# Moving stores to SyncE, half a bias to TensorE, and earlier starts in a two-layer graph kernel

**Profile.** How to read it: one execution, slowest core, us unless ns; L and a number is a source line. 1 busy time by engine, 2 the same in 40 slices (tenths; PEclk the granted TensorE clock), 3 DMA queues, 4 the chain that set the end, 5 groups by cost and what they waited for, 6 DMA issues and landing times. The chain is left out here.

```text
span 1839.7 us, 21047 instructions
## 1 busy us (share of the span) xinstructions
PE 1059.5 (58%) x4207; PEld 853.2 (46%) x4207; DVE 1367.7 (74%) x2252; ACT 666.7 (36%) x1430; POOL 1199.6 (65%) x1301
## 2 busy tenths in 40 slices
PE   0111557667666776676667666622566666666663
PEld 0010335445444554454445544521566666666663
DVE  9468666776677667766776677654799999999897
ACT  0000135555555555555555555420122222222222
POOL 0002677777777777777777777617777777777750
PEclk9999997665665656666655666565555555555555
DMA  5564456445544554455445544533677777777773
GB/s 111 159 260 175 160 152 207 137 142 153 165 136 141 156 164 136 141 158 162 136 142 159 160 139 144 182 108 73 164 192 203 195 189 194 199 195 193 189 177 94
DMA packets 226118, 296.38 MB, mean 161 GB/s; under 512 B 146667, under 2 KB 146963, under 8 KB 225772
## 3 DMA queue, kind: packets, MB, share of 16 engines
q1 hardware_dynamic: 118847, 174.20, 30.3%
q0 software_dynamic: 42336, 54.31, 13.8%
q10 hardware_dynamic: 64788, 66.40, 11.0%
HBM read 157.73 MB, written 137.01 MB: 160 GB/s over the span
## 5 line engine op out<-in xcount | busy, mean ns | idle before, releaser
L655 POOL DMA_INDIRECT ring<-edge_pairs,pair_idx x392 | 377.8, 964 | 176.3 <-issue 117.9
L655 POOL DMA_INDIRECT ring<-xw_table,dst_idx x392 | 373.1, 952 | 156.9 <-issue 115.0
L659 POOL DMA_INDIRECT delta_table<-ring,row_idx x392 | 384.7, 981 | 131.6 <-issue 114.2
L1046 PE MATMUL wide<-feats,w 96*128 96x512 f32 x196 | 192.0, 1081 | 267.7 <-DVE feats L1344 267.7
L787 ACT ACTIVATE wide<-pair_tile,xneg 128x64 f32<-128x64 f32 x720 | 178.3, 299 | 211.5 <-DVE xneg L1359 205.7
L1111 PE MATMUL wide<-pair_tile 128*128 128x64 f32 x800 | 177.2, 423 | 118.3 <-DVE pair_tile L1547 118.3
L1111 PEld LDWEIGHTS wide<-pair_tile 128*128 128x128 f32 x800 | 172.5, 332 | 124.0 <-DVE pair_tile L1547 124.0
L1111 PE MATMUL feat_banks<-pair_tile 128*128 128x64 f32 x768 | 170.1, 423 | 103.2 <-DVE pair_tile L1547 103.2
L1053 PEld LDWEIGHTS p_rows<-w,hidden_ring 128*128 128x128 f32 x784 | 193.0, 330 | 50.6 <-issue 50.6
L1111 PEld LDWEIGHTS feat_banks<-pair_tile 128*128 128x128 f32 x768 | 165.6, 332 | 107.7 <-DVE pair_tile L1547 107.7
L1046 PEld LDWEIGHTS wide<-feats,w 96*128 96x128 f32 x196 | 46.0, 292 | 352.9 <-DVE feats L1344 352.9
(11 more groups left out here) (251 smaller groups left out, 1709.6 us busy)
## 6 DMA issues: line engine op xcount, KB each, us to landing
delta_table<-c_tile SPq DMA_DIRECT2D x49, 512.0 KB, 2.7
pair_tile<-delta_table SPq DMA_DIRECT2D x49, 512.0 KB, 5.7
x_table<-pair_tile ACTq DMA_DIRECT2D x49, 512.0 KB, 4.6
pair_tile<-x_table SPq DMA_DIRECT2D x49, 512.0 KB
pair_tile<-in_x SPq DMA_DIRECT2D x48, 512.0 KB, 4.5
xw_table<-pair_tile SPq DMA_DIRECT2D x44, 512.0 KB, 2.8
pair_tile<-edge_rows SPq DMA_DIRECT2D x441, 32.5 KB
edge_rows<-ring POOLq DMA_DIRECT2D x49, 260.0 KB
```

Of the source, the lines that this page charges most:

```text
L655: pool.indirect_dma_start(out=target, out_offset=None, in_=table, in_offset=bass.IndirectOffsetOnAxis(ap=at, axis=0)).then_inc(ready, 16)
L659: pool.indirect_dma_start(out=table, in_=source, in_offset=None, out_offset=bass.IndirectOffsetOnAxis(ap=at, axis=0)).then_inc(ready, 16)
L1046: pe.matmul(hid_p, w1[:], feats[n][:], start=True, stop=True).then_inc(hid_psum, 1)
```

**Starting point.**

| what | value |
|---|---|
| median of 3 runs | 1846.34 us (1842.25 to 1854.24) |
| the profiled execution's own time | 1841.47 us |
| its span in the profile | 1839.7 us |
| busy: TensorE, VectorE, ScalarE, GpSimd | 58%, 74%, 36%, 65% |

**Reference program.**

```python
def layer0(x, row, edge_attr, u, W1, b1, W2, b2):
    s = segment_sum(edge_attr, row); m = segment_max(edge_attr, row)   # 0 where no edge
    mean = s / maximum(count(row), 1)
    h = relu(concat([s, m, mean, u[0]]) @ W1 + b1)
    return h @ W2 + b2

def layer1(x, row, col, W, b):
    return relu(segment_sum(x[col], row) @ W.T + b)

x = layernorm(x + layer0(x, src, edge_attr, ...))
x = layernorm(x + layer1(x, src, dst, W, b))
```

**Modification.**

- Six groups of layer 0 are gathered before the first scatter instead of four; afterwards GpSimd is four ahead as before.
- In the sort, ScalarE copies only the upper key of each pair out of PSUM; VectorE reads the lower keys from PSUM.
- Between the layers, VectorE starts the first remaining tile when x1 of the tile before is computed; the wait for its store stands before x1 is written again. Two values are loaded earlier by SyncE and ScalarE.
- In layer 1 SyncE issues the stores of the sorted rows and, after each store has landed, the window loads of the tile one before; a tile whose rows are not all stored by then is loaded in a second loop.
- In layer 1 the bias of a tile's lower half enters PSUM as a product of a row of ones with a row of biases, onto which the 8 sums are accumulated; ScalarE's relu reads this half from PSUM. The upper half is added by VectorE as before.

```diff
+EARLY = 6
+SOON = 2
...
-            sp.wait_ge(need_ready, 1)
-            for t in range(STEPS):
+            def l1_keep(s):
+                sp.wait_ge(l1_gathered[s % RN], 16 * STEP_CHUNKS * (s // RN + 1))
+                sp.wait_ge(coded, s + 1)
+                if s >= 1:
+                    sp.wait_ge(rows_out, 16 * s)
+                sp.dma_start(edge_rows[s * STEP_ROWS:(s + 1) * STEP_ROWS, :].rearrange("(n p t) w -> p n (t w)", n=PER, p=P),
+                             near[s % RN].rearrange("p n t w -> p n (t w)")).then_inc(rows_out, 16)
+
+            def l1_loads(t):
                 if t >= 2:
                     sp.wait_ge(g_psum, 2 * (t - 1))
-                stored = sp.value_load(need[0:1, t:t + 1], min_val=16, max_val=16 * STEPS)
-                sp.wait_ge(rows_out, stored)
-                sp.sem_inc(sp_stands, 1)
                 for first in range(0, SP_WINDOWS, BATCH):
...
+            sp.wait_ge(need_ready, 2)
+            for s in range(STEPS):
+                l1_keep(s)
+                t = s + 1 - SOON
+                if t >= 0:
+                    sp.wait_ge(rows_out, 16 * (s + 1))
+                    later = sp.value_load(behind[0:1, t:t + 1], min_val=0, max_val=1)
+                    with sp.If(later < 1):
+                        l1_loads(t)
+                    with sp.Else():
+                        sp.sem_inc(sp_stands, 1)
...
+            sp.wait_ge(rows_out, 16 * STEPS)
+            for t in range(STEPS):
+                later = sp.value_load(behind[0:1, t:t + 1], min_val=0, max_val=1)
+                with sp.If(later > 0):
+                    l1_loads(t)
...
             pool.wait_ge(idx_kept, 1)
-            for g in range(AHEAD):
+            for g in range(EARLY):
                 l0_gather(g)
...
-                if g + AHEAD < GROUPS:
+                if EARLY <= g + AHEAD < GROUPS:
                     l0_gather(g + AHEAD)
...
             for s in range(STEPS):
                 l1_gather(s)
-                if s < AT_ONCE:
-                    l1_keep(s)
-                elif s > AT_ONCE:
-                    l1_keep(s - 1)
-            l1_keep(STEPS - 1)
...
-                act.activation(to[:], p_turn[n % 2], ACT.Copy).then_inc(untangled, 1)
+                d = 2 ** (ROW_LEVELS - 1) if n % 2 else 2 ** (n // 2)
+                act.activation(upper_of(to[:], d), upper_of(p_turn[n % 2], d), ACT.Copy).then_inc(untangled, 1)
...
-                act.wait_ge(gz_ready, 2 * t + h + 1)
+                if h == 0:
+                    act.wait_ge(g_psum, 2 * t + 1)
+                else:
+                    act.wait_ge(gz_ready, t + 1)
                 if t >= 1:
                     act.wait_ge(z_ready, t)
-                act.activation(gr_p[:, rows, :], gz[:, rows, :], ACT.Relu).then_inc(gr_ready, 1)
+                from_ = gz if h else gp[t % 2]
+                act.activation(gr_p[:, rows, :], from_[:, rows, :], ACT.Relu).then_inc(gr_ready, 1)
...
+                if h == 0:
+                    pe.matmul(gp[t % 2][:, 0:HALF_ROWS, :].rearrange("p c f -> p (c f)"), ones_row[:], b_row[:],
+                              start=True, stop=False)
                 for c in range(h * HALF_ROWS, (h + 1) * HALF_ROWS):
-                    ins = pe.matmul(gp[t % 2][:, c, :], hot[t % 2][:, c, :], win[t % 2][:, c, 0:FEAT], start=True, stop=True)
+                    ins = pe.matmul(gp[t % 2][:, c, :], hot[t % 2][:, c, :], win[t % 2][:, c, 0:FEAT], start=h == 1,
+                                    stop=h == 1 or c == HALF_ROWS - 1)
...
                 dve.wait_ge(left_out, (i + 1) * 16)
+                dve.wait_ge(x1_out, 16 * TURNED)
                 dve.wait_ge(x_turned, i + TURNED)
...
-            dve.wait_ge(x1_out, 16 * (PLAN - FIRST))
+            dve.wait_ge(x1_ready, TURNED)
             dve.sem_inc(left_dve, LD)
...
                 if t < STEPS:
-                    l1_bias(t, 0)
+                    l1_bias(t)
                 if t + 1 < STEPS:
                     l1_hot(t + 1, 1)
-                if t < STEPS:
-                    l1_bias(t, 1)
```

More of the change, by code:

```diff
@@ L60 @@
 AHEAD = 4
-AT_ONCE = 2
+EARLY = 6
 STEPS = GROUPS // PER
@@ L208, in gnn_kernel @@
         need_s = sb("need_s", [1, STEPS], I32)
+        over = sb("over", [1, STEPS])
+        over_any = sb("over_any", [1, STEPS])
+        behind = sb("behind", [1, STEPS], I32)
         visit_i = sb("visit_i", [P, BCOLS], I32)
@@ L240, in gnn_kernel @@
         b_b = sb("b_b", [P, FEAT])
+        b_row = sb("b_row", [1, HALF_ROWS * FEAT])
         eps = sb("eps", [P, 1])
@@ L434, in first_row, with upper_of @@
                                       skip_runtime_bounds_check_because="a block starts after as many of the EDGES sorted rows as lie before it")
+        def upper_of(keys, dist):
+            return keys.rearrange("p (a t d) -> p a t d", t=2, d=dist)[:, :, 1, :]
         def planned(tile):
@@ L561, in _ @@
                     l0_tile(s)
+            done = sp.value_load(plan[0:1, PLAN:PLAN + 1], min_val=0, max_val=STEPS - 2)
+            left = sp.value_load(plan[0:1, PLAN + 1:PLAN + 2], min_val=1, max_val=STEPS - 1)
             sp.wait_ge(y_ready, 2 * (TURNED - 1))
@@ L570, in _ @@
             sp.wait_ge(y_ready, 2 * TURNED)
-            done = sp.value_load(plan[0:1, PLAN:PLAN + 1], min_val=0, max_val=STEPS - 2)
-            left = sp.value_load(plan[0:1, PLAN + 1:PLAN + 2], min_val=1, max_val=STEPS - 1)
             with sp.Fori(0, left) as i:
@@ L599, in _ @@
                 sp.dma_start(x1_in[t % 2], x1_table[tile_rows(t), :].rearrange("(p c) f -> p c f", p=P)).then_inc(x1_back[t % 2], 16)
-                if t == 2:
+            sp.wait_ge(need_ready, 2)
[9 more added lines that the diff above has]
+                        sp.sem_inc(sp_stands, 1)
+                if s == SOON:
                     sp.wait_ge(counted, 1)
                     sp.dma_start(block_rows[:, 1].unsqueeze(0), before_b, allow_slow_non_contiguous=True).then_inc(before_out, 16)
+            sp.wait_ge(rows_out, 16 * STEPS)
[3 more added lines that the diff above has]
+                    l1_loads(t)
+                with sp.Else():
+                    sp.sem_inc(sp_stands, 1)
             sp.wait_ge(visits_ready, 1)
@@ L864, in _ @@
             act.wait_ge(plan_ready, 1)
+            done = act.value_load(plan[0:1, PLAN:PLAN + 1], min_val=0, max_val=STEPS - 2)
+            left = act.value_load(plan[0:1, PLAN + 1:PLAN + 2], min_val=1, max_val=STEPS - 1)
             for s in range(FIRST, PLAN):
@@ L890, in left_finish @@
                 act.wait_ge(left_dve, (i + 1) * LD + L_DONE)
-            done = act.value_load(plan[0:1, PLAN:PLAN + 1], min_val=0, max_val=STEPS - 2)
-            left = act.value_load(plan[0:1, PLAN + 1:PLAN + 2], min_val=1, max_val=STEPS - 1)
             turns_keep(TURNED - 1)
@@ L1107, in add_rows @@
                 pe.wait_ge(hot_ready, 2 * t + h + 1)
-                if t >= 2:
-                    pe.wait_ge(gz_ready, 2 * (t - 2) + h + 1)
+                if t >= 2 and h == 0:
+                    pe.wait_ge(gr_ready, 2 * (t - 2) + 1)
+                elif t >= 2:
+                    pe.wait_ge(gz_ready, t - 1)
+                if h == 0:
+                    pe.matmul(gp[t % 2][:, 0:HALF_ROWS, :].rearrange("p c f -> p (c f)"), ones_row[:], b_row[:],
+                              start=True, stop=False)
                 for c in range(h * HALF_ROWS, (h + 1) * HALF_ROWS):
-                    ins = pe.matmul(gp[t % 2][:, c, :], hot[t % 2][:, c, :], win[t % 2][:, c, 0:FEAT], start=True, stop=True)
+                    ins = pe.matmul(gp[t % 2][:, c, :], hot[t % 2][:, c, :], win[t % 2][:, c, 0:FEAT], start=h == 1,
+                                    stop=h == 1 or c == HALF_ROWS - 1)
                 ins.then_inc(g_psum, 1)
@@ L1183, in _, with exchange @@
             link(dve.tensor_scalar(K[1][:], K[0][:], sign[:, 0:1], None, ALU.mult))
-            def exchange(bufs, cur, dist, mirrored=False, ends_phase=None):
+            def exchange(bufs, cur, dist, mirrored=False, ends_phase=None, lower_keys=None):
                 a = bufs[cur][:].rearrange("p (a t d) -> p a t d", t=2, d=dist)
@@ L1189, in exchange @@
                 left, right = a[:, :, 0, :], a[:, :, 1, :]
+                if lower_keys is not None:
+                    left = lower_keys.rearrange("p (a t d) -> p a t d", t=2, d=dist)[:, :, 0, :]
                 back = slice(None, None, -1) if mirrored and dist > 1 else slice(None)
@@ L1216, in constants @@
                 dve.wait_ge(w_turned, 1)
+                mark(dve.tensor_copy(b_row[:].rearrange("a (c f) -> a c f", f=FEAT),
+                                     b_b[0:1, :].unsqueeze(1).broadcast_to([1, HALF_ROWS, FEAT])))
                 link(dve.memset(w_two[:], 0.0))
@@ L1237, in _ @@
                 for d in range(m, -1, -1):
-                    cur = exchange(KT, cur, 2 ** d, ends_phase=turn_ready if d == 0 else None)
```

(22 more changed lines are left out.)

**Outcome.** Run time went up by 10.5%.

The changed kernel takes 2043.1 us (median of 4 runs, 2041.41 to 2044.31), the kernel before 1849.33 us beside it: ratio 1.1048, interval [1.1014, 1.1082]. The profiled execution's span is 2042.5 us.

The account below looks back on a forecast made before the run. The prediction took a loop between ScalarE and VectorE, about 10.9 us per tile, to bound layer 1. Its terms, mostly at the ends of stages, summed to about -30 us on 1846 us: 1816 us, range 1788 to 1848 us.

Parts of the forecast that it names:

- 0 to -5 us for the steady part: Layer 1's steady tiles: moving the store off GpSimd (0.75 us issue) and dropping a 0.68 us bias addition gives 0 to -5 us.
- The other side: Layer 1, SyncE's store, landing and nine windows exceed 12 us per tile: 50 us more, near 1868 us; slower 0.13.
- The bias: Layer 1, VectorE: removing the 0.68 us bias addition mostly lengthens its 0.71 us idle time before the sum.
- Eight more gathers ahead of layer 0's first scatter, -7 us: Layer 0, GpSimd: eight more gathers fill its 7.35 us of standing before the first scatter, -7 us.
- The sort's copies, -1 us: In the sort, the changed copies and their PSUM reads give -1 us.
- The seam between the layers, waiting for x1 itself, -7 us: Between layers, loads wait for x1 (ready 1192.43) instead of its store (issued 1199.65), -7 us.
- Filling layer 1, -12 us: Start of layer 1: third tile's loads begin at 1280 instead of 1293.65, GpSimd only gathering, tiles opened two steps ahead, -12 us.

**Why the prediction was wrong.**

It forecast 1816 us, from 1788 to 1848; the kernel took 2043.1 us, 10.5% more than before. The main cause is the place of the store in SyncE's program: each store of sorted rows now stands behind the x1 load of the tile before, and that load waits for VectorE. It closes a loop: VectorE's z (relu plus x1), x1 load, store, 5.06 us until it lands, ScalarE's four window loads of 2.79 us, which need those rows and stand ahead of the relu, then relu and z. The step of layer 1 went from 10.98 to 14.70 us, 171 us in 46 steps. With the next step's store issued ahead of the window loads, so that its landing passes under them, the kernel took 1902.72 us. The second cause is the loop that looks for late tiles: only the last of 49 is left to it, and between its last x1 load in the main loop (until 1957.85 us) and the last tile's first window load (2003.54 us) SyncE walked through 48 branches that loaded nothing, while VectorE waited 42 us; cut to the last tile, another 42.1 us went, to 1860.65 us. With stores and loads put back as before and all the rest of the change kept it took 1841.19 us, 0.996 [0.9934, 0.9986] of the kernel before.

- **"0 to -5 us for the steady part"** is the step that failed. It asked what the store costs GpSimd (0.75 us, off the path) and not what it waits for in its new place, nor who waits for it. Before, GpSimd issued it without regard to VectorE's z, and the chain of waits through a step (1499 to 1512 us) holds no landing of a store. With the stores back on GpSimd and the rest of the change kept, the step was 11.19 us (11.18 with the bias product alone in the kernel before).
- **The other side was named, at 1868 us and a chance of 0.13, and mis-sized.** It took SyncE's own sequence, with a landing of 5 us, at over 12 us per step. That is what ran once the x1 load stood behind the store: 12.72 us, 1952.01 us in all. It left out the wait for z ahead of the store (another 2 us per step) and the branches of the second loop (42 us), and so forecast 22 us more than before where 194 came. The Trainium skill, "Perfetto Trace Analysis", section "DMA Instruction — HWDGE (DVE, Sync)", warns that a transfer's record covers the issue and not the movement, and that a write's semaphore can come surprisingly late; the trace agrees with the first, 0.41 us of issue and 5.06 us to landing, and no run here shows how much of the 5.06 us is movement.
- **The bias: right.** That taking half of its addition from VectorE would only lengthen VectorE's wait held: with TensorE's product for it alone, in the kernel before, the wait went from 0.71 to 1.57 us and the time to 0.9982 [0.9963, 1.0].
- **Eight more gathers ahead of layer 0's first scatter, -7 us: about -0.6.** The idle time before the first scatter fell from 7.35 to 2.25 us, but 5.12 us came back before the third group's scatters: the first groups wait for VectorE's results, not for gathers. GpSimd's last block of scatters began 4.2 us earlier (1173.74, then 1169.56), of which 3.6 were there before the first gather (170.88, then 167.30).
- **The sort's copies, -1 us: 3.6 us came ahead of the first gather, where the sort lies.** No run changed the copies alone, so how much of this they gave is not shown.
- **The seam between the layers, waiting for x1 itself, -7 us: about -1.4, of which 0.4 were left at layer 1's first gather.** The loads were issued 11.2 us earlier (1199.65, then 1188.47), but VectorE's addition began only 5.6 us earlier (1204.85, then 1199.23), 4.2 of them inherited: from the second load's issue to the addition passed 10.3 us instead of 4.7. Two stores of 512 KB were now issued right behind the loads; that they held the loads up is not shown by a run.
- **Filling layer 1, -12 us: -8.6 at the third tile's loads** (1293.65, then 1285.08), 4.6 of them inherited, so the filling itself gave about 4; the steps behind it then cost 171 us more.

The forecast sum was -30 us, or -18 without the earlier filling of layer 1; with the stores on GpSimd, where that filling is not had, the rest gave 5 us.

What stays open: with the next store issued ahead of the window loads and the second loop cut to the last tile, the kernel was still 19.5 us slower than with the stores on GpSimd, 0.43 us per step. Its trace shows 0.65 us per step more for one read of an address on ScalarE, about 1.3 us after the store's issue, against 0.11 us with the stores on GpSimd. The size fits, but that this is the cause was not isolated: the run with the store between the window loads and the x1 load had no such slow read, yet there the store's landing stood before the windows again.

**What to carry to other kernels.**

When a transfer moves to another engine's program, write down what stands ahead of it there and who waits for its landing: an issue of 0.4 us carried a landing of 5 us and a wait for another engine into the step here. A loop that only skips costs its branches: put it where nobody waits, or bound it by what can be late. An addition taken from an engine that then waits for another one gained nothing here; look first at what ends the wait behind it.

**What the hardware showed that I had not expected.**

A pass through a branch that loads nothing took about 0.91 us on SyncE (43.8 us for 48, from the first pass's read at 1958.06 us to the last tile's at 2001.85). The rows of its read into a register, its register operation and the comparison add up to about half of that (engine, operation, count: ns shortest/median/longest; the comparison is of the main loop's branch):

```profile
L630 SPq TENSOR_LOAD <-behind x46: 263/266/1034, 1958.1 to 1999.2; - x46
L630 SPq FUSED_REGOPS  x46: 147/147/159, 1958.6 to 1999.5; - x46
```

```profile
L621 SPq COMPARE_BRANCH  x76: 34/36/38, 1402.5 to 1957.9; - x76
```

The Trainium skill, "Advanced Engine Details and Errata", section "Control Flow Timing", gives about 108 ns for a compare-and-branch; by it alone 48 passes would be an estimated 5 us, and the trace shows 36 ns for the comparison and over eight times the page's figure for the pass.

A read of an address into a register, 0.27 to 0.28 us in the median, took 0.70 to 1.13 us once in 37 of about 40 steps on ScalarE when SyncE had issued a store of 260 KB 0.98 to 1.55 us before (the kernel with the next store first and the second loop over the last tile alone).
